# A 16-head attention and expert kernel: where TensorE computes its two maximum units within an attention step

## What was changed

One of the two maximum units of a step moves from behind the last scores to between scores (s+1,2) and the context matmuls. The other stays at the end of the step. No instruction is added or removed.

```diff
@@ def step(s), in the TensorE block
                 if s + 1 < ALL_STEPS:
                     scores(s + 1, 1)
                     scores(s + 1, 2)
+                if first is not None:
+                    max_scores(first)
                 add_ctx(s)
                 if s + 1 < ALL_STEPS:
                     scores(s + 1, 3)
                 if s + 2 < ALL_STEPS:
                     scores(s + 2, 0)
-                if first is not None:
-                    max_scores(first)
+                if second is not None:
                     max_scores(second)
                 for what, n in beside(s):
```

## The computation

```python
# x: (4, 1024, 128), 16 heads of width 8; q, k rotated
scores = jnp.einsum('bhqd,bhkd->bhqk', q, k) / math.sqrt(hd)
attn = jax.nn.softmax(scores, axis=-1)
ctx = jnp.einsum('bhqk,bhkd->bhqd', attn, v)
return ctx.transpose(0, 2, 1, 3).reshape(B, S, D) @ Wo.T
```

## Where the time went without the edit

| | |
|---|---|
| median of 3 runs | 1133.08 us (1128.63 to 1140.41) |
| the profiled execution | 1136.92 us, its span 1135.0 us, mean granted clock 0.892 |
| busy over the span | PE 919.5 us, DVE 816.6 us, ACT 726.1 us, POOL 344.8 us |
| reductions of the maxima (L860, DVE) | 512, 599.3 us, mean 1220 ns |
| exponentials (L791, ACT) | 1024, 539.6 us, mean 604 ns |
| context matmuls (L710, PE) | 2048 records, 292.2 us |
| score matmuls (L697, PE) | 1024, 267.7 us |
| maximum matmuls (L676, PE) | 1024, 194.4 us |
| from 300 to 800 us | 344 reductions, so 172 steps; DVE busy with them 403.9 us |
| from 176 to 256 us | 64 reductions, so 32 steps; DVE busy with them 73.39 us of 80 |

### One profiled run, no edit

How to read it: one execution, slowest core, us unless ns; L and a number is a source line. 1 busy time by engine, 2 the same in 40 slices (tenths; PEclk the granted TensorE clock), 3 DMA queues, 4 the chain that set the end, 5 groups by cost and what they waited for, 6 DMA issues and landing times. The chain is left out here.

```text
span 1135.0 us, 17971 instructions
## 1 busy us (share of the span) xinstructions
PE 919.5 (81%) x5934; PEld 364.3 (32%) x5934; DVE 816.6 (72%) x1138; ACT 726.1 (64%) x1580; POOL 344.8 (30%) x596
## 2 busy tenths in 40 slices
PE   2363569999999999879998888989988699887782
PEld 1231012222223122212222221222221098876682
DVE  4885989999998888869897987898740035522265
ACT  0133028888888788758887776888886366543451
POOL 1432000000001531240253052035225057576483
PEclk9667559999999899979999998999996599998896
DMA  4054330422430000340000010000001022122433
GB/s 121 0 224 160 144 127 2 155 75 82 154 111 19 29 22 9 104 131 29 15 16 29 2 47 21 29 29 1 1 4 36 2 62 62 53 62 64 117 103 107
DMA packets 57050, 72.69 MB, mean 64 GB/s; under 512 B 9505, under 2 KB 37665, under 8 KB 56961
## 3 DMA queue, kind: packets, MB, share of 16 engines
q1 hardware_dynamic: 52416, 62.21, 16.9%
q0 software_dynamic: 4544, 9.35, 2.4%
HBM read 30.08 MB, written 41.06 MB: 63 GB/s over the span
## 5 line engine op out<-in xcount | busy, mean ns | idle before, releaser
L860 DVE TENSOR_REDUCE half_max<-ps_max 128x2 f32<-128x1024 f32 x512 | 599.3, 1220 | 86.6 <-PE ps_max L676 64.3
L791 ACT ACTIVATE probs<-ps_scores 128x512 f32<-128x512 f32 x1024 | 539.6, 604 | 125.6 <-PE ps_scores L697 115.9
L710 PE MATMUL ps_ctx<-probs,v_grp 128*32 128x512 f32 x2048 | 292.2, 645 | 0.7 <-ACT probs L791 0.7
L697 PE MATMUL ps_scores<-q_set,k_set 51*128 51x512 bf16 x1024 | 267.7, 403 | 28.4 <-ACT probs L791 18.1
L676 PE MATMUL ps_max<-k_set,q_set 48*128 48x512 bf16 x1024 | 194.4, 408 | 67.3 <-DVE half_max L860 53.6
L697 PEld LDWEIGHTS ps_scores<-q_set,k_set 51*128 51x128 bf16 x1024 | 69.5, 94 | 361.2 <-ACT probs L791 318.1
L613 POOL TENSOR_TENSOR ctx<-turned,inv_sum 128x128 f32<-128x128 f32 x32 | 13.0, 406 | 401.6 <-DVE inv_sum L883 401.6
L1491 ACT ACTIVATE hid<-ps_up,w_tile 128x128 f32<-128x128 f32 x312 | 89.1, 370 | 68.2 <-PE ps_up L1629 54.8
L1460 POOL DMA_INDIRECT y_rows<-y,y_to x78 | 92.2, 1182 | 54.1 <-DVE y L1528 36.8
L676 PEld LDWEIGHTS ps_max<-k_set,q_set 48*128 48x128 bf16 x1024 | 50.9, 96 | 173.6 <-DVE half_max L860 155.7
L1528 DVE TENSOR_TENSOR y<-ps_down,w_tile 128x128 f32<-128x128 f32 x78 | 22.8, 292 | 114.1 <-PE ps_down L1639 67.5
(11 more groups left out here) (192 smaller groups left out, 648.0 us busy)
## 6 DMA issues: line engine op xcount, KB each, us to landing
slots<-zero_rows SPq DMA_DIRECT2D x43, 387.0 KB, 6.0
q_terms<-parts SPq DMA_DIRECT2D x24, 256.0 KB, 2.5
k_terms<-parts SPq DMA_DIRECT2D x24, 256.0 KB, 3.2
q_set<-q_terms SPq DMA_DIRECT2D x32, 192.0 KB
k_set<-k_terms SPq DMA_DIRECT2D x32, 192.0 KB
slots_in<-slots SPq DMA_DIRECT2D x78, 64.5 KB
rows<-y_rows SPq DMA_DIRECT2D x16, 256.0 KB, 4.5
w_all<-in_we SPq DMA_DIRECT2D x1, 2048.0 KB
```

The costliest lines, as they stand in the source:

```text
L697: pe.matmul(bank[:], k_set[g % SETS][operand, u, tile * P:(tile + 1) * P], q_set[g % SETS][operand, u, c * BANK:(c + 1) * BANK], start=Tru ...
L710: ins = pe.matmul(ps_ctx[32 * head:32 * head + 32, :], v_grp[g % 2][:, tile, head, :], probs[:, s % RING, head, :], start=tile == 0, stop= ...
L791: act.activation(probs[:, s % RING, place, :], ps_scores[n % BANKS_S][:], ACT.Exp, scale=float(HD) ** -0.5).then_inc(slot_taken, 1)
L860: dve.reduce_max(half_max[g % 2][:, c, 2 * u:2 * u + 2, tile], ps_max[n % 2][:].rearrange("p (r n) -> p r n", r=2), axis=AX.X).then_inc(ma ...
```

## Timing with the edit

Run time went up by 3.0%.

The changed kernel is slower: 1170.4 us (median of 10 executions, 1160.15 to 1182.06) against 1132.33 us (10 executions, 1128.58 to 1140.41) for the kernel before. The ratio is 1.0305, with a 95% interval of 1.0259 to 1.0352.

The account below looks back on a forecast made before the run. The prediction took the TensorE-ScalarE loop, grown from 2.3 or 2.39 to about 2.6 us, to pass VectorE's 2.36 us pace; four fifths of up to 51 us gave +40 us, 1173 us, range 1136 to 1190 us.

Parts of the forecast that it names:

- the full charge: In the loop through TensorE and ScalarE, the moved unit adds its time in each of 234 steps: up to 51 us.
- priced a unit at 0.22 us: On TensorE, four maximum matmuls take 0.60 us where one takes 0.38, so a unit holds it for about 0.22 us.
- the unit cost nothing at its old place: Before, both units lie where TensorE waits for the exponential anyway, with 0.53 us of idle weight load.
- built the loop from single rows: TensorE and ScalarE, from weight load at 344.87 us to ScalarE done at 347.15: 2.3 us, against 2.39 between contexts.
- a fifth of the charge: Absorbed where TensorE waited long for VectorE and at starts of groups; four fifths stay, 0.17 us a step, +40 us.
- The other side of the forecast: A unit ahead of the context feeds VectorE earlier and more evenly: 1099 us; faster by over 1% had chance 0.10.
- The size of the benefit, 34 us: Half of VectorE's 49.4 us wait for maxima in 172 steps goes, scaled to 234 steps: 1133 - 34 = 1099 us.

## Review

### Why the prediction was right, and where it was off

The main cause of the slowdown: the moved maximum unit (two matmuls on TensorE, whose results VectorE reduces) stands inside the loop that runs from one exponential on ScalarE through TensorE's context and score matmuls to the next exponential, and lengthens each step with maximum units from 2.39 to 2.61 us. Moved one place earlier, ahead of the score matmuls that wait for the exponential and so into TensorE's wait ahead of that loop's matmuls, it costs nothing (1137.82 us against 1136.1 us). With both units in the loop the step is 2.82 us and the kernel takes 1227.28 us.

- The forecast was 1173 us, up to 51 us for 234 steps, of which four fifths were taken. Measured were 1170.4 us, 38 us above the kernel before. That the forecast came within 3 us is partly luck, as executions of the changed kernel lie between 1160.15 and 1182.06 us. With VectorE's reductions halved in both orders, the difference was 50.6 us, and a group of 16 steps at the full clock grew by 3.5 us, 0.22 us a step: the full charge was sized rightly.
- The forecast priced a unit at 0.22 us from matmuls that overlap in pairs. Measured were 0.22 us (2.39 to 2.61) and, for the second unit, 0.21 us (2.61 to 2.82).
- The forecast said that the unit cost nothing at its old place, as TensorE waits there for the exponential. The kernel with the unit ahead of that wait shows that this stretch holds it free of charge.
- The forecast built the loop from single rows and got 2.3 us, against a measured distance of 2.39 us, and left open which of the two it was. Its rows make 347.15 - 344.87 = 2.28 us, so that step was short by 0.11 us. With VectorE's work halved the distance stayed at 2.39 us, so this is the loop's own length. The terms left out are the gaps between one engine's end and the next one's start: with the reduction halved, an exponential ends at 265.38 + 0.54 = 265.92 us and the weight load that waited for it comes at 266.02 us.
- The forecast expected a fifth of the charge to be absorbed, where TensorE waits long for VectorE and at the starts of groups. The size was about right (36.9 us over the steps with units, of about 51), the first place too. The second was not seen: the first step of a group went from 2.88 to 3.09 us, so it bears the full charge. In the first groups, the steps are longer by 0.22 us except where VectorE also splits the maxima of a finished group. There the two steps in question, in the third group of 16 steps, took 2.39 + 3.73 us before and 3.14 + 3.09 us after, only 0.11 us more in place of 0.43. Of the 233 distances, about 150 grew by 0.19 to 0.25 us. In the sixth group the router's work on VectorE makes the steps longer in both orders, and that group went from 49.1 to 49.9 us; with the reductions halved it went from 42.7 to 46.6 us. The clock has a part in the 49.1 us. In the kernel before, TensorE waited there 1.57 us for VectorE, the granted clock then stood at 0.50, and two steps took 3.69 and 3.03 us in place of 2.39:

```profile
383.36 0.39 PE L676 MATMUL ps_max<-k_set,q_set 48*128 48x512 bf16 x2 [1.57 <-DVE half_max L860]
...
386.00:388.00 2.00, 2.00 (x12) 0.29 (x6) 0.69 (x1) 0.69 (x3) 1.90 (x3) 0.50 0.00 0
```

In the kernel after, the clock was low in that group for a shorter time (0.57 on average from 424 to 428 us). So what a group with router work gained or lost is not the order's doing alone.

What TensorE does in a step where VectorE also splits maxima is seen in the timeline of the kernel before at 193 to 199 us, in the first group:

```profile
193.91 4.61 DVE L860 TENSOR_REDUCE half_max<-ps_max 128x2 f32<-128x1024 f32 x4
...
195.19 0.39 PE L676 MATMUL ps_max<-k_set,q_set 48*128 48x512 bf16 x2 [0.25 <-DVE half_max L860]
...
196.32 0.39 PE L676 MATMUL ps_max<-k_set,q_set 48*128 48x512 bf16 x2 [0.74 <-DVE half_max L860]
```

and of the kernel after, in the step that answers to it:

```profile
197.67 4.61 DVE L861 TENSOR_REDUCE half_max<-ps_max 128x2 f32<-128x1024 f32 x4
...
198.94 0.39 PE L676 MATMUL ps_max<-k_set,q_set 48*128 48x512 bf16 x2 [0.21 <-DVE half_max L861]
199.26 0.16 PEld L710 LDWEIGHTS ps_ctx<-probs,v_grp 128*32 128x32 f32 x8 [0.23 <-ACT probs L792]
```

Before, both units are asked for back to back at the end of a step, and TensorE stands still for 0.25 and 0.74 us until VectorE has caught up. After, a whole context lies between the units and each step leaves VectorE more time, and only 0.21 us of waiting are left. From 300 to 800 us, TensorE's waits for a maximum buffer fell from 22.6 to 10.6 us; this is the row of the kernel before:

```profile
PE ps_max L676 <- DVE half_max L860: 22.6, 25, 1.9
```

The other side of the forecast named a benefit of units that are spaced more evenly. A small benefit is there, but that the spacing brings it is not shown. In the third group, VectorE's work made the two steps 0.85 us longer in the order before (2.39 + 3.73 us, against 2.39 + 2.88 with the reductions halved) and 0.53 us longer in the changed order (2.61 + 3.09 with the reductions halved). With both units close together inside the loop, the same two steps took 3.43 + 3.31 us, 0.62 us more than before where two units would add 0.86, so there too a part was absorbed, without spacing. With the units spaced and the moved one ahead of the wait they took 3.57 + 2.88 us, 0.33 us more than before, so there spacing gained nothing. That a slower loop leaves VectorE more time to catch up would explain a part of what is absorbed, with the units together or apart; how much, no run separates.

The size of the benefit, 34 us, was wrong as an effect of the order: VectorE's idle time ahead of a reduction was mostly slack of an engine that the loop paced, and it grew from 49.4 to 64.9 us. A gain of 34.0 us did come when VectorE's reductions were halved in the order before (1136.1 to 1102.11 us), mostly from steps in which VectorE has other work as well, and in part from a clock that stayed up in some of them, while the plain step stayed at 2.39 us.

### What to carry to other kernels

Where two engines hand work back and forth, follow the loop from one wait to the same wait a step later, and place side work just ahead of the wait that closes it, not just behind it: here one place in the order made the difference between a ratio of 1.0305 and one of 0.9965 to the kernel before. To size such a loop, take the other engines' work down in an experiment and read the distance that stays, since a sum of single rows misses the gaps between engines. An engine's idle time ahead of an instruction is a possible gain only in the steps where that engine sets the pace.

### What was not expected of the hardware

The last 22 steps have the same work in both kernels, yet took 66.6 us before and 57.6 us after. In windows of the kernel before (us, busy and count by engine, then the granted clock, DMA share, GB/s), and behind them one of the kernel after:

```profile
860.00:862.00 2.00, 0.48 (x1) 0.10 (x1) 0.00 (x0) 1.13 (x3) 0.70 (x2) 0.89 0.09 31
862.00:866.00 4.00, 3.74 (x17) 0.63 (x20) 0.00 (x0) 2.37 (x5) 3.08 (x4) 0.50 0.16 52
```

```profile
904.00:908.00 4.00, 3.74 (x15) 0.43 (x12) 0.00 (x0) 2.45 (x5) 2.93 (x4) 0.50 0.16 52
```

These are the matmuls that ended TensorE's idle time ahead of the stretch at 0.50, first in the kernel before and then in the kernel after:

```profile
861.52 0.61 PE L697 MATMUL ps_scores<-q_set,k_set 51*128 51x512 bf16 x1 [1.58 <-ACT probs L791]
```

```profile
901.70 0.39 PE L697 MATMUL ps_scores<-q_set,k_set 51*128 51x512 bf16 x1 [1.57 <-ACT probs L792]
```

In both, TensorE sat idle for about 1.6 us ahead of a score matmul, and the granted clock then stood at 0.50, the 1.2 GHz level. At that level the contexts are 3.69 us apart in place of 2.39. In the kernel before it stayed so in all of the remaining steps (0.50 from 866 to 896 us). In the kernel after, the distance was back at 2.39 us four steps later. The long time was met in both orders: 66.6 us before, and 66.2 us in the changed order with halved reductions. The short one was met twice, in the changed kernel and in the one with the unit right behind the context. So the order alone does not decide it; whether it makes the short time likelier is open, as one execution of each kernel was profiled.

The mean granted clock also differs between executions of one and the same kernel, and the time with it: two executions of the changed one took 1160.15 us at a mean granted clock of 0.908 and 1176.62 us at 0.884. Why the clock stays low for a longer or a shorter time was not tried.
